# A fused attention and gated feed-forward kernel: orders of work of their own for the first and the last group

## What was changed

All the operations, their shapes and their buffers stay. Each engine's one loop is replaced by a written-out list for the first group (on VectorE and SyncE the first two), a loop over the middle groups in a new order, and a written-out list for the last groups. The semaphore of the sine product becomes a list of two, of which only the first is used (`SINES_ON_POOL` is empty), so its waits stay what they were. The cut diff shows the heads and tails of the lists:

```diff
 @block.sync
-            for turn in range(15):
-                load_w2(turn - 2, 2)
-                load_codes(turn - 1, 2)
-                load_w1(turn - 2, 0)
...
+            load_w1(-1, 0)
+            load_w1(-1, 1)
+            load_codes(0, 1)
+            load_codes(0, 2)
+            load_codes(0, 3)
+            swap(0, "K0")
+            load_w1(-1, 2)
...
+            for turn in range(3, 6):
...
 @block.vector  (the tail)
-                accumulate(turn - 7, 2, 1)
-                rope_sin_product(turn - 6, "Q0")
-                add_partial(turn - 6, "Q2", 1)
-                prob_lo(turn - 7, 3, 1)
...
-                prob_lo(turn - 7, 3, 2)
-                gate(turn - 7, 3)
-                scales_of_second_half(turn)
-                add_y(turn - 7, 1, 0)
...
-                prob_lo(turn - 7, 3, 3)
...
+            prob_lo(7, 3, 0)
+            prob_lo(7, 3, 1)
+            finish(7, 2)
+            inverse_sums(7, 3, 1)
+            accumulate(7, 2, 1)
+            prob_lo(7, 3, 2)
+            gate(7, 3)
+            prob_lo(7, 3, 3)
+            gate(7, 4)
+            add_y(7, 1, 0)
...
 @block.tensor  (the head)
-            for turn in range(10):
...
-                transpose_x(turn, 4)
...
-                transpose_x(turn, 5)
...
-                project(turn, "K0", 0)
...
+            project(0, "K0", 0)
+            project(0, "K0", 1)
+            project(0, "K0", 2)
+            project(0, "K0", 3)
+            transpose_x(0, 4)
+            project(0, "Q0", 0)
+            project(0, "Q0", 1)
+            project(0, "Q0", 2)
+            transpose_x(0, 5)
...
+            for turn in range(2, 7):
...
 @block.tensor  (the tail)
+            attend(7, 2, 1)
+            project_o(7, 2, 0, 0)
+            project_o(7, 2, 0, 1)
+            project_o(7, 2, 1, 0)
+            project_o(7, 2, 1, 1)
+            ffn2(7, 1, 0, 0)
+            ffn2(7, 1, 0, 1)
+            attend(7, 3, 0)
+            ffn2(7, 1, 1, 0)
+            ffn2(7, 1, 1, 1)
+            attend(7, 3, 1)
+            project_o(7, 3, 0, 0)
+            project_o(7, 3, 0, 1)
+            project_o(7, 3, 1, 0)
+            project_o(7, 3, 1, 1)
```

More of the change, by code:

```diff
@@ new lines, in _ @@
+            load_w2(0, 2)
+            load_codes(1, 2)
+            transpose_prob(0, 0, 0)
+            load_w2(0, 3)
+            transpose_prob(0, 0, 1)
+            swap(0, "K1")
+            load_codes(1, 3)
+            swap(0, "Q4")
+            load_codes(1, 4)
+            swap(0, "Q5")
+            load_codes(1, 5)
+            swap(0, "Q6")
+            transpose_prob(0, 1, 0)
+            load_codes(1, 6)
+            swap(0, "Q7")
+            load_codes(1, 7)
+            load_codes(1, 8)
@@ new lines, in _ @@
+            swap(1, "K1")
+            load_codes(2, 3)
+            load_codes(2, 4)
+            load_codes(2, 5)
+            swap(1, "Q4")
+            load_codes(2, 6)
+            transpose_prob(1, 1, 0)
+            swap(1, "Q5")
+            load_codes(2, 7)
+            load_w1(1, 0)
+            load_codes(2, 8)
+            swap(1, "Q6")
+            swap(1, "Q7")
+            transpose_prob(1, 1, 1)
+            load_w1(1, 1)
+            transpose_prob(1, 2, 0)
+            transpose_prob(1, 2, 1)
@@ new lines, in _ @@
+            load_codes(6, 0)
+            load_codes(6, 1)
+            load_codes(6, 2)
+            transpose_prob(5, 0, 0)
+            transpose_prob(5, 0, 1)
+            swap(5, "K1")
+            load_codes(6, 3)
+            load_codes(6, 4)
+            load_codes(6, 5)
+            swap(5, "Q4")
+            load_codes(6, 6)
+            transpose_prob(5, 1, 0)
+            swap(5, "Q5")
+            load_codes(6, 7)
+            load_w1(5, 0)
+            load_codes(6, 8)
+            swap(5, "Q6")
@@ new lines, in _ @@
+            swap(5, "Q7")
+            transpose_prob(5, 1, 1)
+            load_w1(5, 1)
+            transpose_prob(5, 2, 0)
+            transpose_prob(5, 2, 1)
+            load_codes(6, 9)
+            load_w1(5, 2)
+            load_codes(7, 0)
+            swap(6, "K0")
+            swap(6, "Q0")
+            swap(6, "Q1")
+            transpose_prob(5, 3, 0)
+            swap(6, "Q2")
+            load_w1(5, 3)
+            swap(6, "Q3")
+            transpose_prob(5, 3, 1)
+            load_codes(7, 1)
@@ new lines, in _ @@
+            load_w2(6, 0)
+            load_w2(6, 1)
+            load_codes(7, 2)
+            load_w2(6, 2)
+            load_w2(6, 3)
+            load_codes(7, 3)
+            transpose_prob(6, 0, 0)
+            transpose_prob(6, 0, 1)
+            swap(6, "K1")
+            load_codes(7, 4)
+            load_codes(7, 5)
+            load_codes(7, 6)
+            load_codes(7, 7)
+            load_codes(7, 8)
+            swap(6, "Q4")
+            load_codes(7, 9)
+            transpose_prob(6, 1, 0)
@@ new lines, in _ @@
+            swap(7, "K1")
+            swap(7, "Q4")
+            swap(7, "Q5")
+            load_x_again(7, 1)
+            transpose_prob(7, 1, 0)
+            swap(7, "Q6")
+            swap(7, "Q7")
+            transpose_prob(7, 1, 1)
+            transpose_prob(7, 2, 0)
+            transpose_prob(7, 2, 1)
+            transpose_prob(7, 3, 0)
+            transpose_prob(7, 3, 1)
+            store(7, 0)
+            store(7, 1)
+            store(7, 2)
+            store(7, 3)
+            store(7, 4)
@@ L389, in _ @@
+            store(7, 5)
+            store(7, 6)
+            store(7, 7)
             sp.wait_ge(out_landed, 16 * TT)
@@ new lines, in _ @@
+            normalise_tokens(0, 4)
+            normalise_tokens(0, 5)
+            normalise_tokens(0, 6)
+            normalise_tokens(0, 7)
+            scale_v(0)
+            rope_cos(0, "K0")
+            rope_cos(0, "Q0")
+            split_lo_v(0)
+            scale_b(0, 0)
+            rope_sum(0, "K0")
+            rope_sum(0, "Q0")
+            rope_cos(0, "Q1")
+            rot_lo(0, "K0")
+            rope_sum(0, "Q1")
+            rot_lo(0, "Q0")
+            rot_lo(0, "Q1")
+            rope_cos(0, "Q2")
@@ new lines, in _ @@
+            rope_cos(0, "Q3")
+            rope_sum(0, "Q2")
+            rope_sum(0, "Q3")
+            rot_lo(0, "Q2")
+            rot_lo(0, "Q3")
+            split_lo_b(0, 0)
+            scale_b(0, 1)
+            scale_b(0, 2)
+            split_lo_b(0, 1)
+            scale_b(0, 3)
+            split_lo_b(0, 2)
+            rope_cos(0, "K1")
+            split_lo_b(0, 3)
+            rope_cos(0, "Q4")
+            rope_sum(0, "K1")
+            rope_sum(0, "Q4")
+            rope_cos(0, "Q5")
@@ new lines, in _ @@
+            rot_lo(0, "K1")
+            rot_lo(0, "Q4")
+            rope_cos(0, "Q6")
+            rope_sum(0, "Q5")
+            rope_cos(0, "Q7")
+            rot_lo(0, "Q5")
+            rope_sum(0, "Q6")
+            rope_sum(0, "Q7")
+            rot_lo(0, "Q6")
+            rot_lo(0, "Q7")
+            scale_v(1)
+            split_lo_v(1)
+            rope_cos(1, "K0")
+            rope_cos(1, "Q0")
+            rope_sum(1, "K0")
+            rot_lo(1, "K0")
+            rope_sum(1, "Q0")
@@ new lines, in _ @@
+            rope_sum(6, "Q1")
+            rot_lo(6, "Q1")
+            rope_cos(6, "Q3")
+            rope_sum(6, "Q2")
+            rope_sum(6, "Q3")
+            rot_lo(6, "Q2")
+            rot_lo(6, "Q3")
+            scale_b(6, 0)
+            scale_b(6, 1)
+            scale_b(6, 2)
+            scale_b(6, 3)
+            rope_cos(6, "K1")
+            split_lo_b(6, 0)
+            split_lo_b(6, 1)
+            split_lo_b(6, 2)
+            split_lo_b(6, 3)
+            rope_cos(6, "Q4")
@@ new lines, in _ @@
+            rope_sum(6, "K1")
+            rot_lo(6, "K1")
+            rope_cos(6, "Q5")
+            rope_sum(6, "Q4")
+            rope_cos(6, "Q6")
+            rope_sum(6, "Q5")
+            rot_lo(6, "Q4")
+            rot_lo(6, "Q5")
+            rope_sum(6, "Q6")
+            rope_cos(6, "Q7")
+            rot_lo(6, "Q6")
+            rope_sum(6, "Q7")
+            rot_lo(6, "Q7")
+            rope_cos(7, "K0")
+            scale_b(7, 0)
+            scale_v(7)
+            rope_sum(7, "K0")
@@ new lines, in _ @@
+            rope_cos(7, "Q0")
+            scale_b(7, 1)
+            scale_b(7, 2)
+            rope_sum(7, "Q0")
+            rot_lo(7, "K0")
+            rot_lo(7, "Q0")
+            rope_cos(7, "Q1")
+            rope_sum(7, "Q1")
+            split_lo_v(7)
+            rope_cos(7, "Q2")
+            rope_sum(7, "Q2")
+            rot_lo(7, "Q1")
+            rot_lo(7, "Q2")
+            rope_cos(7, "Q3")
+            rope_sum(7, "Q3")
+            rot_lo(7, "Q3")
+            scale_b(7, 3)
@@ new lines, in _ @@
+            split_lo_b(7, 0)
+            rope_cos(7, "K1")
+            split_lo_b(7, 1)
+            split_lo_b(7, 2)
+            split_lo_b(7, 3)
+            rope_sum(7, "K1")
+            rope_cos(7, "Q4")
+            rope_sum(7, "Q4")
```

(391 more changed lines are left out.)

1239 lines of the change are left out of this document (946 added, 293 removed).

## The computation

```
xn = layernorm(x)
q, k, v = xn @ dequant(q_codes), xn @ dequant(k_codes), xn @ dequant(v_codes)
q, k = rope(q), rope(k)
attn = softmax(q @ k.T * 128**-0.5 + causal_mask)
s = (attn @ v) @ dequant(o_codes)
g = silu(gelu(xn @ inter_w + inter_b) @ output_w + output_b)
out = x + s * g
```

## The kernel as it stood

| | before |
|---|---|
| time, median of 3 runs | 718.21 us (717.5 to 719.09) |
| profiled execution: its own time | 721.68 us |
| profiled execution: its span | 719.8 us |
| granted TensorE clock, mean | 0.995 |
| PE busy | 668.1 us (93%) |
| DVE busy | 634.6 us (88%) |
| ACT busy | 504.7 us (70%) |
| POOL busy | 418.0 us (58%) |
| chain that ended last, by engine | PE 47%, DVE 26%, issue 9%, ACT 8%, POOL 5%, DMA 3% |

### Profiler output for the unedited kernel

One profiled execution on the slowest core, in us unless ns is written; L12 is line 12 of the kernel. 1 busy time (PEld: TensorE's weight loads), 2 busy tenths in 40 slices (PEclk: granted clock), 3 DMA queues, 4 the chain that ended last, 5 costly groups with the idle time before them and its releaser, 6 DMA issues.

```text
span 719.8 us, 14582 instructions
## 1 busy us (share of the span) xinstructions
PE 668.1 (93%) x4512; PEld 385.7 (54%) x4512; DVE 634.6 (88%) x1518; ACT 504.7 (70%) x1308; POOL 418.0 (58%) x332
## 2 busy tenths in 40 slices
PE   2878999999999899999999999999999999999975
PEld 2263555746466464855456464665547455574632
DVE  5799989798999989788998998879999998879977
ACT  3578596767869497675867678685976858686761
POOL 2695737486375745767274773848368573748500
PEclk9999999999999999999999999999999999999999
DMA  9447634584356733656356842647345762328425
GB/s 328 158 119 197 166 63 94 121 208 100 89 141 161 198 77 80 154 143 144 73 131 157 205 92 64 148 110 195 79 111 143 202 148 60 86 40 210 69 44 140
DMA packets 139276, 94.38 MB, mean 131 GB/s; under 512 B 105920, under 2 KB 106176, under 8 KB 139200
## 3 DMA queue, kind: packets, MB, share of 16 engines
q1 hardware_dynamic: 139056, 93.38, 53.3%
q10 hardware_dynamic: 144, 0.07, 0.0%
HBM read 45.18 MB, written 2.10 MB: 66 GB/s over the span
## 4 chain that ended last, share of the span: by engine, by line
PE 47%; DVE 26%; issue 9%; ACT 8%; POOL 5%; DMA 3%; SPq 1%; POOLq 0%; ACTq 0%; DVEq 0%
DVE part L867 8%; PE ps_proj L1168 6%; PE ps_proj L1169 5%; PE ps_o L1263 5%; PE ps_o L1265 5%; PE ps_o L1264 5%; DVE rope_sin L875 4%; DVE prob L914 3%; PE ps_proj L1149 3%; PE ps_proj L1151 3%; PE ps_proj L1150 3%; POOL rot L439 3%; DVE w_lo L944 2%; ACT prob L634 2%; DMA rope_sin<-part 2%
## 5 line engine op out<-in xcount | busy, mean ns | idle before, releaser
L431 POOL TENSOR_TENSOR rot<-part,const 128x512 f32<-128x512 f32 x80 | 113.0, 1416 | 90.3 <-DVE part L867 90.3
L867 DVE SCALAR_TENSOR_TENSOR part<-ps_proj,q_scale,part 128x512 f32<-128x512 f32 x192 | 143.1, 746 | 13.4 <-PE ps_proj L1169 9.6
L439 POOL TENSOR_TENSOR rot<-rot,rope_sin 128x512 f32<-128x512 f32 x80 | 103.6, 1296 | 46.8 <-DVE rope_sin L875 46.8
L1168 PE MATMUL ps_proj<-xnT_hi,wq_code 128*128 128x512 f16 x256 | 98.2, 384 | 5.8 <-DVE part L867 4.8
L914 DVE SCALAR_TENSOR_TENSOR prob<-ps_s,rowinv,prob 128x128 f16<-128x128 f32 (+1 forms) x256 | 93.4, 410 | 11.0 <-ACT prob L634 10.2
L1263 PE MATMUL ps_o<-wb_hi,aT_hi 128*128 128x512 f16 x256 | 97.9, 382 | 3.3 <-DVE acc L937 1.7
L1169 PE MATMUL ps_proj<-xnT_lo,wq_code 128*128 128x512 f16 x256 | 97.7, 382 | 0.0
L1264 PE MATMUL ps_o<-wb_lo,aT_hi 128*128 128x512 f16 x256 | 97.6, 381 | 0.0
L1265 PE MATMUL ps_o<-wb_hi,aT_lo 128*128 128x512 f16 x256 | 97.5, 381 | 0.0
L607 ACT ACTIVATE qT_hi<-rot 128x512 f16<-128x512 f32 x64 | 40.5, 633 | 68.7 <-POOL rot L439 68.2
L451 POOL TENSOR_TENSOR qT_lo<-rot,qT_hi 128x512 f16<-128x512 f32 x64 | 78.9, 1236 | 14.1 <-ACT qT_hi L607 14.1
(11 more groups left out here) (112 smaller groups left out, 1822.8 us busy)
## 6 DMA issues: line engine op xcount, KB each, us to landing
code_ring<-codes SPq DMA_DIRECT2D x80, 256.0 KB, 3.4
rope_sin<-part SPq DMA_DIRECT2D x160, 128.0 KB, 2.3
scale_buf<-scales SPq DMA_DIRECT2D x40, 256.0 KB, 5.2
w_stage<-w SPq DMA_DIRECT2D x32, 256.0 KB, 3.0
yacc<-x SPq DMA_DIRECT2D x4, 512.0 KB, 5.5
pT<-prob SPq DMA_TRANSPOSE x64, 3.7
scale_buf<-x SPq DMA_DIRECT2D x1, 1024.0 KB, 5.7
b_stage<-x SPq DMA_DIRECT2D x1, 1024.0 KB, 6.1
```

The source lines that it names most:

```text
L431: nc.gpsimd.tensor_tensor(rot[:, n % SLOTS, :], part[:, n % SLOTS, :], cos_t, ALU.mult).then_inc(cos_done, 1)
L439: nc.gpsimd.tensor_tensor(rot[:, n % SLOTS, :], rot[:, n % SLOTS, :], rope_sin[:, n % SLOTS, :], ALU.add).then_inc(rope_done, 1)
L867: nc.vector.scalar_tensor_tensor(out=part[:, n % SLOTS, :], in0=ps_proj[k % 2][:, :], scalar=scale, in1=part[:, n % SLOTS, :], op0=ALU.mul ...
L1168: nc.tensor.matmul(ps_proj[k % 2][:, :], w, xnT_hi[:, k, tokens], start=True, stop=False)
```

## A guess before measuring

TensorE was taken to bound the middle, with VectorE close behind and room only at the two ends. 718.2 us less 5 at the start and 4 at the end, nothing in the middle, gave 709 us, range 700 to 716.

## Timing with the edit

Faster: a run takes 1.1% less time than it did.

The kernel got faster: 710.75 us (median of 4 runs, 710.29 to 711.02) against 718.65 us for the kernel before, run beside it (4 runs, 717.5 to 719.93). The ratio is 0.9889, with a 95% interval of 0.987 to 0.9908; that is 7.9 us less. The profiled execution of the changed kernel took 711.02 us, with a span of 709.2 us.

A forecast was written before the change was run, and what follows sets the result against it.

The forecast's parts named there:

- a head of about 5 us: Start: K0's projection begins some 4 us earlier, and better order up to 40 us gives about 1 us more.
- a tail of about 4 us: End: last low half of probabilities goes ahead of the feed-forward sum, its transpose hidden under feed-forward matmuls; about 4 us.
- a middle of nothing: Middle groups: new order, TensorE idle 3.59 us in the 84 us stretch; counted as nothing either way.
- K0's projection ahead of two transposes: Start: K0's projection no longer waits behind the transposes of tokens 4 and 5; some 4 us earlier.
- the rest of the order: Between 20 and 40 us TensorE idles 4.5 us behind VectorE's partial sums and splits; about 1 us gained.
- The way named for a slower kernel: Six middle groups: TensorE waits for VectorE some 2.5 us more each, about 724 us; chance of slower 0.11.

The follow-up runs named there:

- K0's move and four more: Kernel before with K0's projection first, two evictions earlier on ScalarE, K0's sine product later on VectorE, GpSimd's new order for K0 and Q0 to Q3: 718.27 us.
- the runs with the tail left out: Changed kernel with old order from group 6's first feed-forward product: 713.32 us; kernel before with only the head new: 713.57 us.

## Looking back

### Why the prediction was near, and which of its steps failed

The measured 710.75 us lie within 1.8 us of the forecast 709 us, and the sum was made of a head of about 5 us, a tail of about 4 us and a middle of nothing. That the sum came so near is in part luck: the tail was put too high by 2 to 3 us, and about 2 us that the three parts give only together were not in the sum. The main cause of the outcome is the head: with the new order of the first group alone the kernel took 713.57 us against 718.13 us, 4.6 us of the 7.9.

- **The head's size held, its cause did not.** The prediction gave about 4 us to one move, K0's projection ahead of two transposes that wait for the second half of the layer norm, and about 1 us to the rest of the order. The start did move as said, from 19.59 to 15.87 us. But that move done alone in the kernel before gave 718.61 us against 718.13 us: nothing. Putting the transposes back ahead of K0 in the changed kernel cost 3.1 us (0.9932 in place of 0.9889 of the time before), and the whole later timeline shifted by about 3 us. So the early start and the rest of the head's order need each other. The prediction took an earlier start of the first matmul for time gained, without following the tiles behind it.
- **What handed the early start back.** In the old lists, other work stands ahead of what the next tiles wait for. With K0 moved alone, TensorE waited 2.1 us for ScalarE, which read the V codes ahead of K0's first part, and 1.7 us for a partial sum of Q1, which VectorE made behind K0's sine product. The second hold is in the trace of before too: VectorE starts the sine product at 28.07 us and Q1's first sum at 29.55, and TensorE, which needs the bank that this sum empties, stands for 1.6 us until 30.35. In the changed kernel the first two sums of Q1 stand ahead of the sine product, and TensorE's longest wait for a partial sum up to 40 us is 0.7 us. Each engine starts its operations in the order of its list; that is what the starts in these traces show. The Trainium skill, page "PSUM — Partial Sum Buffer", section "Engine vs sequencer instructions", says so of ScalarE, VectorE and GpSimd: their queues are "strict FIFO".
- **What the moves are worth.** GpSimd stood idle for 7.9 of the 30 us between 20 and 50 us and for 1.7 after the change; with its old order for K0 and Q0 to Q3 put back in the changed kernel the time was 712.91 us and not 710.75, a cost of about 2 us that is not certain, as the intervals overlap. With K0's move and four more that release these chains in the kernel before, it took 718.27 us against 719.22 us, and with the first scores moved behind the values too 717.05 us against 718.59 us. These six moves give 1.5 of the 4.6 us. The remaining hold that the trace shows, two splits of weights on VectorE in front of the softmax's low half, was not run, so which moves carry the other 3 us stays open.
- **The tail was mis-sized: 4 us forecast, 1.2 us when done alone and 2.3 us when put back in the changed kernel.** The step said that the last low half of the probabilities waits behind the sum of the feed-forward output and that its transpose would be hidden once it stands ahead. It did stand behind: in the trace of before VectorE ends the operation ahead of that sum at 699.74 us and starts the low half at 701.31, so going first could give at most 1.6 us. The transpose is now sent 9.3 us earlier (692.8 in place of 702.1 us). The rest of that goes with the last scores, which moved on TensorE from 693.4 to 678.9 us, with the masks and exponentials behind them, and with the earlier arrival of all the work; no run separates the two. The transpose is hidden now: two waits of 2.1 and 1.9 us in front of the product with the values are gone. But TensorE's waits for VectorE to empty the output bank grew from 2.9 to 3.7 us, and the prediction counted no new wait.
- **The tail's 4 us were read from one trace, and traces differ.** From the last sum of group 6 to that of group 7 the four traces with the new tail take 59.1 us. Of the seven with the old tail three, that of before among them, take 62.9 to 63.2 us: the last transpose lands after 4.9 to 5.3 us, and TensorE waits 1.9 to 2.2 us for it. Three take 61.8 us: it lands after 3.7 us, a wait of 0.7 us. In these six the wait of 2.1 us in front of the product with the values is followed by eight matmuls at the lower clock level (0.43 us apart and not 0.22), which costs about 1.6 us, a term that the prediction did not have. In the seventh, the old tail put back in the changed kernel, the wait is followed by matmuls 0.22 us apart, the wait for the last transpose is 0.5 us, and the distance is 60.7 us. So by traces the last group gains 1.5 to 4.1 us; the timed 1.2 and 2.3 us lie at the lower end of that or under it.
- **The middle was right at nothing:** with its new order alone 718.06 us against 718.13 us. The way named for a slower kernel, TensorE held up by VectorE in the middle groups, did not come about.
- **The parts do not add up.** Head, middle and tail alone give 5.9 us, together 7.9. Each part alone has one or two joins of lists that were not made for each other, and by the runs with the tail left out the missing 2 us lie in the tail and perhaps the middle (0.9 us, not certain). This is as far as the intervals go.

### What to carry to other kernels

Moving the first matmul forward was worth here only what the in-order lists behind it let through: follow the tiles on every engine to the first point where the pipeline is full, and count the lead that is left there. The lists of the steady state put work ahead of the first group's tiles that held them back, so the first and the last group were worth lists of their own, and single moves gave little until the lists of all engines changed together. At the end, ask what the freed engine will wait for next (here the one output bank) before the removed wait is booked as gain, and look at more than one trace: the same list took up to 2.5 us more or less in its last group.

### What the runs showed of the hardware

One VectorE operation had two durations, by what GpSimd did at the time. The split of the first feed-forward weights (128x512, one f32 and one f16 input in SBUF) in the changed kernel, where the three durations are least, median and longest:

```profile
L1515 DVE SCALAR_TENSOR_TENSOR w_lo<-w_stage,w_hi x16: 689/1570/1753, 19.7 to 542.4; 128x512 f16<-128x512 f32 x16
```

Three of the 16 have no GpSimd operation beside them in the trace and took 0.69 us. One started 0.3 us before a GpSimd operation ended and took 0.84 us. The twelve others, which run beside GpSimd operations, took 1.17 to 1.75 us. The Trainium skill, page "SBUF — State Buffer", section "SBUF: two separate sides", says that such an operation of VectorE and one of GpSimd share a port pair that one of them holds for a whole instruction; the trace agrees. For this change it means that GpSimd's packed work in the head is not free for VectorE; how much of the lead that took was not measured.

TensorE's clock differed between traces whose lists for the last group are the same, the old ones: behind the same wait of 2.1 us in front of `attend` eight matmuls started 0.43 us apart in six traces (granted clock 0.79 over 8 us) and 0.22 us apart in the seventh (1.00). What decides it is not shown.
